# One table set on ScalarE, two x buffers, wv gathered through POOL's queue, and a new interleaving, in a three-stage decoder kernel

**Profiler page.** How to read it: one execution, slowest core, us unless ns; L and a number is a source line. 1 busy time by engine, 2 the same in 40 slices (tenths; PEclk the granted TensorE clock), 3 DMA queues, 4 the chain that set the end, 5 groups by cost and what they waited for, 6 DMA issues and landing times.

```text
span 2790.3 us, 52824 instructions
## 1 busy us (share of the span) xinstructions
PE 2405.9 (86%) x19200; PEld 1936.7 (69%) x19200; DVE 1885.4 (68%) x4590; ACT 1545.5 (55%) x4682; POOL 695.6 (25%) x1065
## 2 busy tenths in 40 slices
PE   4888989899888988899888888888998888898974
PEld 3676777777777777677777777777777777677753
DVE  4567777677777666776667777666777666777653
ACT  3555565555556655555555556555556655556532
POOL 0122222222222222222222222222232222222221
PEclk9989999999999999999999999999999999999976
DMA  3011111111101111101111101111101111101111
GB/s 104 8 39 46 30 36 36 42 43 47 46 24 31 47 39 46 47 24 31 46 39 46 47 24 31 47 39 46 46 24 39 39 39 47 46 24 39 31 31 38
DMA packets 267460, 109.68 MB, mean 39 GB/s; under 512 B 215234, under 2 KB 248258, under 8 KB 267202
## 3 DMA queue, kind: packets, MB, share of 16 engines
q1 hardware_dynamic: 258498, 89.54, 13.0%
q10 hardware_dynamic: 8704, 16.78, 1.6%
HBM read 89.51 MB, written 16.78 MB: 38 GB/s over the span
## 4 chain that ended last, share of the span: by engine, by line
PE 41%; DVE 20%; issue 13%; ACT 11%; POOL 7%; SPq 4%; DMA 4%; DVEq 0%; POOLq 0%; ACTq 0%
PE ps_g L582 32%; PE ps_g L590 6%; ACT p_a L932 4%; DMA p_all<-in_L_ffn_Wq 3%; ACT w_sel_hi L1096 3%; POOL qk_rot L1561 3%; DVE qk L1216 3%; PE ps_s L582 3%; POOL p_all L1648 3%; SPq L555 2%; SPq L558 2%; DVE x_res L1279 2%; ACT L932 1%; DVE ln_stat_c L1186 1%; DVE ln_stat_a L1186 1%
## 5 line engine op out<-in xcount | busy, mean ns | idle before, releaser
L932 ACT ACTIVATE p_a<-ps_s,neg_max 128x128 f32<-128x128 f32 (+1 forms) x1024 | 416.2, 434 | 4.2 <-DVE neg_max L1223 2.9
L1561 POOL TENSOR_TENSOR qk_rot<-qk_rot,const 128x512 f32<-128x512 f32 x128 | 164.4, 1284 | 773.9 <-DVE qk_rot L1209 773.9
L582 PE MATMUL ps_g<-x_t_hi,wqkv_hi 128*128 128x256 f32 x1024 | 296.2, 289 | 2.0 <-DVE x_t_lo L1199 1.9
L582 PE MATMUL ps_g<-x_t_lo,wqkv_hi 128*128 128x256 f32 x1024 | 285.7, 279 | 0.0
L582 PE MATMUL ps_g<-x_t_hi,wqkv_lo 128*128 128x256 f32 x1024 | 285.5, 279 | 0.0
L1223 DVE TENSOR_REDUCE neg_max<-ps_s 128x2 f32<-128x256 f32 (+1 forms) x512 | 255.2, 544 | 37.1 <-PE ps_s L582 36.8
L590 PE MATMUL ps_g<-const,p_a 128*128 128x128 f32 x1536 | 242.8, 286 | 25.5 <-ACT p_t L987 22.4
L987 ACT COPY p_t<-ps_g 128x384 f32<-128x384 f32 x256 | 119.6, 480 | 205.6 <-PE ps_g L590 203.7
L590 PEld LDWEIGHTS ps_g<-const,p_a 128*128 128x128 f32 x1536 | 176.8, 145 | 78.3 <-ACT p_t L987 31.2
L932 ACT ACTIVATION_READ_ACCUMULATOR p_a<-ps_s,neg_max 128x1 f32 x1024 | 224.1, 219 | 0.0
L1648 POOL TENSOR_SCALAR p_all<-p_all,f_rec,g_bc 128x256 f32<-128x256 f32 x256 | 140.4, 559 | 305.0 <-DVE f_rec L1462 305.0
(11 more groups left out here) (205 smaller groups left out, 6450.1 us busy)
## 6 DMA issues: line engine op xcount, KB each, us to landing
x_tok<-in_x SPq DMA_DIRECT2D x32, 512.0 KB, 3.7
ctx<-in_ctx SPq DMA_DIRECT2D x64, 256.0 KB, 3.5
p_all<-in_L_ffn_Wq SPq DMA_DIRECT2D x128, 128.0 KB, 2.6
pt_all<-in_L_ffn_Wk SPq DMA_DIRECT2D x128, 128.0 KB, 3.0
y_out<-in_L_ffn_Wv SPq DMA_DIRECT2D x128, 128.0 KB, 3.1
out<-y_out ACTq DMA_DIRECT2D x32, 512.0 KB, 2.8
x<-in_L_attn_Wqkv SPq DMA_DIRECT2D x2, 512.0 KB, 7.5
p_all<-in_L_attn_Wqkv SPq DMA_DIRECT2D x1, 512.0 KB, 4.1
```

The source lines that it names most:

```text
L582: return nc.tensor.matmul(o, l, r, start=first, stop=last)
L932: return nc.scalar.activation(o, i, f, **kw)
L1561: g.tensor_tensor(qk_rot, qk_rot, c["sin"].unsqueeze(1).to_broadcast([P, 2, T]), ALU.mult).then_inc(sin_scaled.sem)
```

**Old kernel.**

| what | before |
|---|---|
| time, median of 3 runs (lowest to highest) | 2789.17 us (2787.59 to 2791.32) |
| profiled execution: time, span | 2792.06 us, 2790.3 us |
| PE busy | 2405.9 us, 86% |
| DVE busy | 1885.4 us, 68% |
| ACT busy | 1545.5 us, 55% |
| POOL busy | 695.6 us, 25% |
| mean granted TensorE clock | 0.952 of full speed |
| DMA moved | 109.68 MB, mean 39 GB/s |

**Task.**

```python
x = _layernorm(x + attn(x, Wqkv, Wout))        # 16 heads of 32, rotary, causal window of 256
x = _layernorm(x + mlstm(x, ctx, ctx, ...))    # 4 heads of 128, log_sigmoid gates, RMS norm
x = _layernorm(x + ffn(x, Wq, bq, Wk, bk, Wv, bv, Wr, br, Wo, bo))
# ffn: per batch a router (x @ Wr + br, mean over tokens, softmax) picks the top 4 of 16 heads
# of 64; q, k, v of the picked heads times their gates; softmax attention; @ Wo + bo
```

**Change tried.**

`ScalarE` loads one named table set ahead of its first activation. `x` gets two buffers used in turn; the residual is read from the buffer itself and the sum written over it, so the copy `x_res` goes, and the load of x for batch b+1 waits for `x1` of batch b-1. The four gathers of wv are issued by POOL after its picks, those of wq and wk by SyncE as before. All five strings of `ORDER` (228 turns each) and all of `BANKS` are new.

```diff
 ORDER = {
     "tensor": (
-        "bbaabcbbbacbcabaaaabcbcaabaacccbacaabcccabbabbcabacabaccbbbcbbaabaacaaaaacaccaaabcaaaaacaacacaccaccacacacacacb"
+        "acbcbbaacabbabbbaccabbacabcbbaaaabbaababcababcbcbcbbabbaabbbcbbbbbcabbbbbbabbbaccacccacaaacaacccaacacbaaacaaaa"
...
 BANKS = {
-    "v": "12", "turn": "2313330120220230", "ctx": "13", "x1": "02", "gate_t": "3", "decay": "20", "h": "3121",
+    "v": "32", "turn": "2322213123011203", "ctx": "22", "x1": "33", "gate_t": "0", "decay": "10", "h": "1203",
...
-    x_tok = sb("x_tok", [P, TT, D])
-    x_res = sb("x_res", [P, TT, D])
+    x_tok = [sb(f"x_tok{i}", [P, TT, D]) for i in range(2)]
...
-    y_a = x_res
+    y_a = x_tok
...
             if b + 1 < NB:
-                sp.wait_ge(*x_kept(b))
-                sp.wait_ge(*full[("x", TT - 1), b])
+                if b:
+                    sp.wait_ge(*x1_made(b - 1))
                 load_x(b + 1)
...
-            for j in range(3):
+            for j in range(2):
                 for k in range(KF):
                     engine.dma_start(w_raw[j][:, :, k, :], col((wq, wk, wv)[j])[:, :, bass.ds(picks[k], DF)]).then_inc(w_loaded[j].sem, 16)
...
         def stage_a(b):
-            act.wait_ge(*x_loaded(b))
-            if b:
-                act.wait_ge(*x1_made(b - 1))
-            nc.scalar.copy(x_res, x_tok).then_inc(x_kept.sem)
...
+        nc.scalar.preload_act_table_set("natural_log_exp_and_others")
...
-                v.tensor_tensor(y_a[:, t, :], bank[("out", t), b], x_res[:, t, :], ALU.add).then_inc(dve_emptied.sem)
+                v.tensor_tensor(y_a[b % 2][:, t, :], bank[("out", t), b], x_tok[b % 2][:, t, :], ALU.add).then_inc(dve_emptied.sem)
...
+            picks = []
             for k in range(KF):
                 half = slice(DF * (k % 2), DF * (k % 2) + DF)
                 h = g.value_load(r_idx[0:1, k:k + 1], min_val=0, max_val=HF - 1)
                 g.drain()
                 g.tensor_copy(b_sel[half, :, k // 2:k // 2 + 1], bias_col[half, :, bass.ds(h, 1)]).then_inc(b_picked.sem)
+                picks.append(h * DF)
             g.drain()
+            if b:
+                pool.wait_ge(*out_stored(b - 1))
+            for k in range(KF):
+                g.dma_start(w_raw[2][:, :, k, :], col(wv)[:, :, bass.ds(picks[k], DF)]).then_inc(w_loaded[2].sem, 16)
```

More of the change, by code:

```diff
@@ L33 @@
     "tensor": (
-        "bbaabcbbbacbcabaaaabcbcaabaacccbacaabcccabbabbcabacabaccbbbcbbaabaacaaaaacaccaaabcaaaaacaacacaccaccacacacacacb"
-        "caaaaacacccccaaaabbabaacbaacbbcbaccbcabaacababbbbbccacaaacacaaaaaabcccaaccccaaaaaaaabaaaaaaabaaabaaaaaaaaabaaa"
-        "baaacbab"
+        "acbcbbaacabbabbbaccabbacabcbbaaaabbaababcababcbcbcbbabbaabbbcbbbbbcabbbbbbabbbaccacccacaaacaacccaacacbaaacaaaa"
+        "ccccacbcacaaacccacccaabccaaacaccaaacccaacaaabcaacacaaaabaacaacacaaaaacabaaaaaacaaaacacaaaaacaacaaaaaaaacabaaaa"
@@ L37 @@
+        "aaaabaaa"
     ),
     "scalar": (
-        "bcbcbbaaaabbbbbaaccbcbacabbccbbaaccaaabcacabbbacbbccaaaabbaaaabaaaabacbcbbaaacaacaacccccaaccacbbccacaabaaabcac"
-        "acabcaacaaaaaccaabcacaacccccaaaacabccbcaaababcbbbabcaaababcccaaaaacaaaaaaaabcaaabaaabaaaccabcaaaaacaabaaaacaab"
-        "aacaaaaa"
+        "caaabcbbbaaabcbbaacbbccbbabbcabaaababbbbcaaabacbaabcbabbcbcbcbbabaccbabaacbbccbbbbbbcbbacbbcbaaabaccabaacaccac"
+        "ccaacaacaccaccaacaccacaccacaaacaaaccaaaaaacaaacccaccaaaaaccaaaacaaaacaaaaaaaaacaaabaaaacaaabaabaaacaacacaaaaaa"
@@ L42 @@
+        "aaaaacaa"
     ),
     "vector": (
-        "acbcabababccbaacaacbabbbcbbcbaabbcacbcaababaacbbbaaaaaacabcccacaacaaaacacaaabcccaaaaaaccbcaccacaaacbcaacccccca"
-        "cacccaaaabcaaacbccbaaaabbbaaabbbcbabbbcabcaaabaaabbacbbcbcccbaaacacabaacabcaaacabaaacacaaaaaaaaaaaaaaaaabaaaaa"
-        "bcaaaaaa"
+        "abaaababbbcccbccaacbcbaabbacbbaabbbcbababacabbabbbabaabbbcaabbbbbbbbbcaabbbbcbabbbccbabbacccccccacaacbbccaaaac"
+        "acaaccaccaaaccacccaaacccacaacaccaaaacaacaaacacaaacaccaaacabcaacaaaaaacaacaaaaaaacaaaacaacaaaaaaaaaaaaacaaaaaaa"
@@ L47 @@
+        "caaaaaaa"
     ),
     "gpsimd": (
-        "abbaabaabacbabaccbcabcabccabacaabbcacbbcbaacacbacbbbacbcaacbabbcaaabbaaacccbabaaacaaaccabaaaabbabcccaaccccaaab"
-        "abaaaaabacaccaccbacbacaaccaacaabaabcaacbaaaacaabaaaaaacacbaaabaaaaaaaccaccaabacbacbccbaaaccbcaabaaacccabaaabaa"
-        "aaaaacaa"
+        "bbcabaabaabccabaacbcabbbbbccacabbcababcababaccbbcbbababababcababbabbccacabababbccccccbbaababcaacbaabaacabbccba"
+        "aacbbcbcaaaacaaaaaacaaaaaaaaacaaacaaaaccccaaccaaaacacabacaacaacaaacaacaaacaacacaaaaabaaaacccaaaaacaccacabcaaac"
@@ L52 @@
+        "aaacaaaa"
     ),
     "sync": (
-        "accaaccabaabacbabbcaaacacabcbbaccacacacbabaababccaabaaccacbaaaaaaaaacbccaacbbbbccacacbcbcbcaccaaacbacaaaaaabcb"
-        "cccababaaaabbccaaaabacaabcaaccaaaaaacaacbaccacababbabaaabbaaaaacaabbcbcaaabcbbabaabcaaccacaaaaaacaabaaacaaaaac"
-        "ababbaac"
+        "cccbbbbacabaaaaaabccbaaccaaaaaaaaaaacaaabababacacacaacabaabaacbbcabcccaacbaaacaaaccacaaaacaaabaaaaabbcbccccaaa"
+        "aabcacacaaabaacaacaabcbaabbccaacaacabbaaabcccccabbaaaabcbbbaacacaaaccababbaaaaaabbbcbcaabccbacbcbbacacaababccc"
@@ L57 @@
+        "abaacaaa"
     ),
@@ L219, in build @@
     filled, act_emptied, dve_emptied = count("bank_filled"), count("bank_emptied_by_act"), count("bank_emptied_by_dve")
-    x_loaded, ctx_loaded = count("x_loaded", 16), count("ctx_loaded", 32)
-    x_kept, x_hi = count("x_kept"), count("x_hi", TT)
+    x_loaded, ctx_loaded = [count(f"x_loaded{i}", 16) for i in range(2)], count("ctx_loaded", 32)
+    x_hi = count("x_hi", TT)
     shuffled, sin_scaled, roped = (count(n, QUADS) for n in ("qk_shuffled", "qk_sin_scaled", "qk_roped"))
@@ L525, in load_x @@
         def load_x(b):
-            engine.dma_start(x_tok, x[b].rearrange("(t p) n -> p t n", p=P)).then_inc(x_loaded.sem, 16)
+            engine.dma_start(x_tok[b % 2], x[b].rearrange("(t p) n -> p t n", p=P)).then_inc(x_loaded[b % 2].sem, 16)
         def stage_a(b):
@@ L602, in stage_a @@
         def stage_a(b):
-            pe.wait_ge(*x_loaded(b))
-            yield from transposed(b, "x", x_tok)
+            pe.wait_ge(*x_loaded[b % 2](b // 2))
+            yield from transposed(b, "x", x_tok[b % 2])
             def rotary(u):
@@ L1282, in stage_a @@
                 dve.wait_ge(*empty[("out", t), b])
-                stats(b, "a", y_a, t)
+                stats(b, "a", y_a[b % 2], t)
             aggr(b, "a")
@@ L1291, in stage_a @@
             for t in range(TT):
-                m = v.tensor_scalar(x1[:, t, :], y_a[:, t, :], ln["a"][1][:, t, 0:1], ln["a"][2][:, t, 0:1], ALU.subtract, ALU.mult)
+                m = v.tensor_scalar(x1[:, t, :], y_a[b % 2][:, t, :], ln["a"][1][:, t, 0:1], ln["a"][2][:, t, 0:1], ALU.subtract, ALU.mult)
             m.then_inc(x1_made.sem)
```

**Estimate beforehand.** The prediction took TensorE, busy for 86% of the span, as the bound. One table load, 1.28 us, and about 1 us of copy gave 2.3 us a step, 73 us over 32 steps: 2789 to about 2715 us, range 2640 to 2790.

**Outcome.** Faster: a run takes 6.8% less time than it did.

The kernel after takes 2597.24 us, the median of 4 runs, beside 2788.38 us for the kernel before on the same chip: a ratio of 0.9316, 95% interval 0.93 to 0.9332. The time fell by 191 us.

What follows compares the result with a forecast made beforehand.

Steps and rivals of the forecast that it cites:

- The 11 us that the prediction called open: Part of each 83.3 us step open to a better order, a good part of it TensorE waiting for ScalarE.
- the term of the new turns and banks: Whole kernel: they may fill more holes or open others; put at nothing in the middle, left to the range.
- The copy of x: Copy into x_res among a step's first ScalarE copies, 1.06 us; removing it was counted as about 1 us a step.
- The table set: ScalarE: one set ends 64 loads of 1.28 us; one load a step, before the exponentials and v_a, counted as 1.28 us.
- the forecast gain of 74 us: Whole kernel: one table load and about 1 us of copy, 2.3 us a step, given as 73 us over 32 steps.
- The gather of wv by POOL: Leaves SyncE's queue, but wq is first there, so the router's chain hardly shortens; POOL, about 75% free, issues four transfers.
- the slower side of the forecast: POOL's long gather issue holds back rotary products and masks: 3.5 us a step lost, 2.3 gained, 2827 us; slower 0.18.

**Why the prediction was too cautious.**

The main cause of the 191 us is that the new order of turns and the two x buffers work only together. With the three other edits in place, the new turns and banks take the kernel from 2736 to 2597 us, 139 us. Put into the kernel before by themselves they make it slower, from 2794 to 2875 us. With the new turns and the table set but one x buffer and its copy, the kernel takes 2797 us, and the whole gain is gone.

What the new turns and banks take away are three waits of TensorE, for the router's gates, the picked weights and x1 (the layer norm that ends stage a): 3.2 us a step with the old turns and two buffers, and not among the waits that the trace of the kernel after shows (the smallest of them comes to 2.7 us in fourteen steps). What they ask for is that the next batch's x starts before x1 of the batch before has been made. With one residual buffer ScalarE stands at the copy until then, 5.4 us a step (166.0 us in 31 steps), and TensorE stands 5.42 us behind it; with two buffers TensorE's wait there is 0.73 us.

Point by point:

- That TensorE bounds the kernel and that its short waits inside a step, most of all on ScalarE, are what can be won was right. Its idle time fell from 9.1 to 5.2 us a step. The 11 us that the prediction called open come from the whole span's 14%, which has the start and the end in it.
- The step that failed is the term of the new turns and banks, which the prediction put at nothing in the middle of its sum. They were worth 139 us beside the other edits and cost 81 us without them. The trace of before could not have given these numbers; but that buffers and order were changed together was a sign that the edits were not to be summed one by one.
- The copy of x was priced for the wrong thing. The prediction took about 1 us a step for the work of copying. An extra copy of the same size, without the wait, costs 2 us in the whole kernel. It is the wait of a single buffer for the batch before that counts, 200 us, and only in the new order: in the old one ScalarE stood there for 1.1 us in all 32 steps, and the second buffer and POOL's gather together bring nothing beyond the table set (2736 us with them, 2728 without).
- The table set was the right thing on the path, but its term was too small. The prediction counted one load of 1.28 us a step, 41 us in 32 steps. With the old turns the set alone brought 66 us: TensorE's idle time fell by 1.2 us a step, as counted, and its busy time by 1.3 us more, as the clock rose. With the new turns its absence costs 122 us. There one load stands between the exponential and the logarithm of the gates and one between v_a and the router's exponential; TensorE's wait for v_a is 1.89 us instead of 0.63, and its granted clock is 0.50 in the next 6 us. The prediction priced no clock at all, though the trace of before had it, at TensorE's wait for v_a:

```profile
1356.04 0.70 PE L582 MATMUL ps_g<-m_parts,minus_pick 36*128 36x256 f32 x4 [2.53 <-ACT v_a L951]
...
1358.00:1362.00 4.00, 4.00 (x25) 3.94 (x24) 1.33 (x4) 0.54 (x2) 1.14 (x4) 0.64 0.00 0
```

- That the forecast gain of 74 us is near the 58 us that the three other edits bring with the old turns is luck: the table set was counted too low there (41 us for 66) and the copy too high (32 us for nothing).
- The gather of wv by POOL changes nothing, as was expected of its place in the router's chain: with SyncE issuing it the kernel takes 2595.8 us beside 2597.2 us. POOL's issue of four took 3.12 us and did not hold up the masks or the rotary products so that it showed, and the slower side of the forecast did not come.

The costs do not add. The single buffer with its copy takes 200 us and the table loads 122 us when put back one at a time; the kernel with both, and with SyncE's gather too, loses 278 us and not 322. In part this is clock: with both, the clock stays at full behind the wait for v_a in 14 of 16 steps. Which of the turns and banks carry the 139 us was not tried; the lists were exchanged only as a whole.

**What to carry to other kernels.**

Where each engine works in a fixed order, a buffer that is used again too early shows as one wait at the head of an in-order queue, and its price depends on the order: zero in one, 200 us in another. So an edit that frees a buffer and a new order must be priced, and tried, together; an edit that brings nothing with the old order may be what the new one needs. Look at the granted clock in the stretch after each longer wait of TensorE, and count what it costs with the wait; the wait's length alone does not tell it.

**What the runs showed of the hardware.**

In the kernel after without the table set, a wait of TensorE of 1.89 us was followed by a granted clock of 0.50, which is 1.2 of 2.4 GHz, through the next 6 us. In the kernel before with the new turns, a wait of 1.90 us for the same copy left it at 1.00. With the single x buffer put back, waits of 5.42 us, and one of 5.70 us, were followed by 0.50 to 0.53 over the next 5 us in each of the 17 steps between 900 and 2300 us, and in the kernel after waits of 0.73 us and 0.63 us left it at 1.00. So the length of a single wait did not settle the clock, and no run here tells what did.

A switch between the two table sets took 1.28 us of ScalarE, and the next activation started 0.02 us behind the load (1308.90 to 1310.18, then 1310.20). Two of them a step, 2.57 us, came to 3.8 us a step, since part of the price was TensorE's clock. Four gathers of 128 KB each were issued in 3.12 us by POOL and in 2.10 us by SyncE.
